# Gate and up products of the first tile made inside the attention stage, with the setup reordered

**Trace summary.** The page is one execution under the profiler, slowest core; times in us unless marked ns, Lnnn a source line. Parts: engine busy times, 40 slices in busy tenths (PEclk is TensorE's granted clock), DMA queues, the critical chain, the costliest instruction groups (busy, mean ns, idle before and its releaser), DMA issues.

```text
span 1382.9 us, 21752 instructions
## 1 busy us (share of the span) xinstructions
PE 1306.0 (94%) x7803; PEld 969.6 (70%) x7803; DVE 1118.5 (81%) x2496; ACT 271.5 (20%) x461; POOL 732.7 (53%) x703
## 2 busy tenths in 40 slices
PE   6769999888999999999999999999999999999998
PEld 4545454445777777777777777777777777778876
DVE  3998888778888878888778888778888778888845
ACT  3336666653100000000000000000000000000015
POOL 4656656556555556565555555465555555554200
PEclk9979999977999999999999999999999999999999
DMA  9222222211333323333323343223443323433303
GB/s 217 40 67 50 49 48 49 49 18 32 88 93 92 83 56 84 89 95 89 77 64 86 88 92 89 79 63 84 91 94 82 77 64 86 94 82 78 77 1 122
DMA packets 94064, 105.68 MB, mean 76 GB/s; under 512 B 43965, under 2 KB 48837, under 8 KB 93958
## 3 DMA queue, kind: packets, MB, share of 16 engines
q1 hardware_dynamic: 67908, 96.45, 24.6%
q0 software_dynamic: 22016, 2.86, 6.5%
q10 hardware_dynamic: 4034, 4.98, 1.2%
HBM read 99.32 MB, written 4.90 MB: 75 GB/s over the span
## 4 chain that ended last, share of the span: by engine, by line
PE 77%; DVE 14%; issue 4%; ACT 3%; SPq 1%; DMA 1%; DVEq 0%; ACTq 0%
PE cand L547 42%; PE bank L547 35%; DVE one_hot L889 4%; DVE work L873 2%; DVE work L1133 1%; DVE chosen L907 1%; ACT L345 1%; DMA book_in<-in_L_ffn_codebook 1%; DVE x L873 1%; DVE prod L873 1%; ACT work L345 0%; DVE h L1124 0%; DVE small L873 0%; SPq L257 0%; DVE stats_in L1059 0%
## 5 line engine op out<-in xcount | busy, mean ns | idle before, releaser
L324 POOL DMA_INDIRECT stage_down<-in_L_ffn_codebook,idx_down x688 | 730.6, 1062 | 556.0 <-DMA stage_down<-in_L_ffn_codebook,idx_down 372.5
L547 PE MATMUL cand<-one_hot,book 128*128 128x512 f32 (+1 forms) x2816 | 719.3, 398 | 22.1 <-DVE one_hot L889 21.7
L547 PEld LDWEIGHTS cand<-one_hot,book 128*128 128x128 f32 x2816 | 526.2, 190 | 171.2 <-DVE one_hot L889 37.7
L889 DVE TENSOR_SCALAR one_hot<-bc,low_of 128x512 fp32r<-128x512 uint16 (+1 forms) x1408 | 587.0, 478 | 0.4 <-DVE sinp L873 0.2
L907 DVE SCALAR_TENSOR_TENSOR chosen<-bc,high_of,cand 128x512 f32<-128x512 uint16 (+1 forms) x352 | 257.6, 732 | 152.0 <-PE cand L547 151.0
L547 PE MATMUL bank<-x1t_hi,w 128*128 128x512 f32 (+1 forms) x704 | 240.6, 398 | 1.3 <-DVE w L873 1.3
L547 PEld LDWEIGHTS bank<-x1t_hi,w 128*128 128x128 f32 (+1 forms) x704 | 129.1, 185 | 36.0 <-issue 7.3
L547 PE MATMUL bank<-x1t_lo,w 128*128 128x512 f32 (+1 forms) x352 | 139.8, 397 | 0.0
L378 ACT ACTIVATE w<-bank 128x128 fp32r<-128x128 f32 (+1 forms) x88 | 24.0, 273 | 452.6 <-PE bank L547 452.5
L547 PE MATMUL bank<-chosen,adder 128*32 128x128 f32 (+1 forms) x2816 | 93.4, 273 | 0.7 <-DVE chosen L907 0.7
L547 PEld LDWEIGHTS bank<-chosen,adder 128*32 128x32 f32 x2816 | 70.2, 109 | 31.6 <-issue 30.6
(11 more groups left out here) (177 smaller groups left out, 745.3 us busy)
## 6 DMA issues: line engine op xcount, KB each, us to landing
bc<-index_parts SPq DMA_DIRECT2D x320, 256.0 KB, 3.2
stage_down<-in_L_ffn_codebook,idx_down POOLq DMA_INDIRECT x688
bc<-index_parts_rest SPq DMA_DIRECT2D x32, 192.0 KB, 3.2
x<-in_L_attn_x ACTq DMA_DIRECT2D x4, 1024.0 KB, 9.5
out_x<-x SPq DMA_DIRECT2D x16, 256.0 KB, 2.0
index_parts<-parts_t SPq DMA_DIRECT2D x20, 32.0 KB, 1.9
w_in<-in_L_attn_W ACTq DMA_DIRECT2D x2, 256.0 KB
idx_down<-in_L_ffn_idx_down SPq DMA_DIRECT2D x1, 344.0 KB, 7.2
```

Of the source, the lines that this page charges most:

```text
L324: pool.indirect_dma_start(stage_down[k % RING][:, q, j * CS:(j + 1) * CS], None, a["L0_ffn_codebook"], bass.IndirectOffsetOnAxis(ap=idx_do ...
L547: return pe.matmul(dst, lhs, rhs, start=start, stop=stop)
L889: done = v.tensor_scalar(one_hot[quad % 2][:, q, 0:nw], bc[quad % BCS][:, 0:nw], low_of[:, q:q + 1], None, ALU.is_equal)
```

**Starting point.**

- time, median of 3 runs: 1384.27 us (1382.73 to 1384.82)
- time of the profiled execution: 1384.85 us
- its span: 1382.9 us
- TensorE busy: 1306.0 us (94%)
- VectorE busy: 1118.5 us (81%)
- ScalarE busy: 271.5 us (20%)
- GpSimd busy: 732.7 us (53%)
- granted TensorE clock, mean: 0.978

**Computes.**

```python
def _L0_attn_ref(x, ...):
    h = x @ Win.T + bin
    for each of 4 layers:
        y = silu(layernorm(h, l1w, l1b))
        y = sconv(y, phazor, last_conv)      # decaying complex scan along the tokens
        h = h + y * sc_lin
        y = silu(layernorm(h, l2w, l2b) @ W1.T + b1) @ W2.T + b2
        h = h + y
    return layernorm(h, lnl_w, lnl_b) @ Wout.T + bout

def _L0_ffn_ref(x, codebook, idx_gate, idx_up, idx_down):
    Wg = codebook[idx_gate].reshape(1376, 512)
    Wu = codebook[idx_up].reshape(1376, 512)
    Wd = codebook[idx_down].reshape(512, 1376)
    return (silu(x @ Wg.T) * (x @ Wu.T)) @ Wd.T

x = _layernorm(x + _L0_attn_ref(x, ...))
x = _layernorm(x + _L0_ffn_ref(x, ...))
```

**Patch.** In the last three slots of the attention stage TensorE makes the gate and up products of the first tile for the chunks 0, 1 and 2 of x1, and ScalarE and VectorE make the activations of two of them there; the quads of these slots use one candidate bank instead of two, since another holds the up product. The first tile of the gated net then has 20 quads and the products of one chunk; later tiles get 31 or 32 quads. In setup the codebook is loaded in one transfer with rows that lie together and earlier in the order, the chunks 1 to 3 of x are loaded later and from another queue, the split of the indices is copied by ScalarE instead of VectorE, the phases are brought back to length one at every second doubling instead of every one, and the doublings, one-hots and choices stand in a new order. In the attention slots the table of the reciprocal root is loaded right after the Silu that ends the slot, and the two matmuls for the mean squares use 64 rows instead of 128, one the lower and one the upper.

```diff
+    AHEAD_CHUNKS = 3
+    FIRST_QUADS = 20
...
+    def ahead_of(k):
+        return AHEAD_CHUNKS if k == 0 else 0
...
-        return quad % 3 if quad < first else (quad - first) % 2 if quad < AHEAD_QUADS else (quad - AHEAD_QUADS) % 3
+        if AHEAD_QUADS - AHEAD_CHUNKS <= quad < AHEAD_QUADS:
+            return 0
+        return quad % 3 if quad < first else (quad - first) % 2 if quad < AHEAD_QUADS else (0, 2, 1)[(quad - AHEAD_QUADS) % 3]
...
-            count = min(most - first, -(-(ALL_QUADS - first) // left))
+            count = min(most - first, -(-(ALL_QUADS - first) // left)) if n else FIRST_QUADS
...
+        def up_bank(k, c):
+            return cand[1] if k == 0 and c < AHEAD_CHUNKS else bank[1]
+        def project_bank(tile):
+            return bank[tile % 2] if tile < 2 * TPC else bank[1]
...
-            for half in range(2):
-                sp.dma_start(book_in[:, 8 * half:8 * half + 8, :, :],
-                             a["L0_ffn_codebook"][half * CB // 2:(half + 1) * CB // 2, :].rearrange("(h k p) e -> p h k e", k=LT, p=P)
-                             ).then_inc(s["book_in"], 16)
-            for quad in range(BCS):
-                spread_parts(quad)
...
             sp.dma_start(raw[:, 1:FULL, JG:JP], ig[P:last, :].rearrange("(k p) j -> p k j", p=P)).then_inc(s["index_in"], 16)
             sp.wait_ge(s["idx_cleared"], 1)
             sp.dma_start(raw[0:REST, FULL, 0:JG], iu[last:INNER, :]).then_inc(s["index_in"], 16)
             sp.dma_start(raw[0:REST, FULL, JG:JP], ig[last:INNER, :]).then_inc(s["index_in"], 16)
+            load_x(1)
+            for quad in range(BCS):
+                spread_parts(quad)
+            for c in range(2, NC):
+                load_x(c)
...
-            load_x(0)
+            act.dma_start(x[:, 0:TPC, :], x_in[:, 0:TPC, :]).then_inc(s["x_in0"], 16)
...
+            act.dma_start(book_in[:, :, :, :], a["L0_ffn_codebook"].rearrange("(k p h) e -> p k h e", k=LT, p=P)).then_inc(s["book_in"], 16)
             act.dma_start(bout_row[:, :], a["L0_attn_bout"].rearrange("(o v) -> o v", o=1)).then_inc(s["bout_in"], 16)
-            for c in range(1, NC):
-                load_x(c)
...
+            act.wait_ge(s["mag_made"], 1)
+            act.activation(cols[:, :, DECAY], small[:, 9, :], ACT.Tanh).then_inc(s["phase_tanh"], 1)
+            act.wait_ge(s["idx_bits"], 1)
+            act.activation(idx_low[:, 1:TILES, :], low_i[:, 1:TILES, :], ACT.Copy)
+            act.wait_ge(s["idx_bits"], 2)
+            act.activation(idx_high[:, 1:TILES, :], high_i[:, 1:TILES, :], ACT.Copy).then_inc(s["idx_split"], 1)
+            act.preload_act_table(ACT.Abs_reciprocal_sqrt)
...
-            act.wait_ge(s["mag_made"], 1)
-            act.activation(cols[:, :, DECAY], small[:, 9, :], ACT.Tanh).then_inc(s["phase_tanh"], 1)
...
+                if t - ITEMS - 4 >= 0:
+                    silu(0, P, t - ITEMS - 4)
...
+                if t + 1 < ITEMS + 2:
+                    act.preload_act_table(ACT.Abs_reciprocal_sqrt)
...
+                if t - ITEMS - 4 >= 0:
+                    act.wait_ge(s["hn_made"], NC)
+                    product_hi(0, P, t - ITEMS - 4)
...
+                    pe.wait_ge(s["product"], AHEAD_CHUNKS)
+                if quad == AHEAD_QUADS + 1:
                     pe.wait_ge(s["x1_lo"], NT)
...
+            pe.wait_ge(s["rows_in"], 16 * ROW_DMAS)
+            pe.wait_ge(s["x_kept"], 2)
+            pe.transpose(bank[2][:, 0:ROWS], rows[:, :], ident[0:ROWS, 0:ROWS]).then_inc(s["rows_turned"], 1)
...
-            pe.wait_ge(s["rows_in"], 16 * ROW_DMAS)
-            pe.wait_ge(s["w_kept"], 4)
-            pe.transpose(bank[2][:, 0:ROWS], rows[:, :], ident[0:ROWS, 0:ROWS]).then_inc(s["rows_turned"], 1)
-            pe.wait_ge(s["cols_made"], 1)
-            pe.wait_ge(s["w_kept"], 5)
+            pe.wait_ge(s["w_kept"], 6)
...
-            pe.wait_ge(s["w_kept"], 6)
             mm(bank[1][0:1, :], last_cols[0:D, 1:2], woutt[0:D, :]).then_inc(s["bout_sum"], 1)
+            candidates(0)
             pe.wait_ge(s["b1_made"], 1)
             h_in(0, bank[2])
-            candidates(0)
...
-            pe.wait_ge(s["layer_made"], 1)
...
-                    pe.wait_ge(s["x_added"], tile - 1)
+                    pe.wait_ge(s["x_added"], tile - 1 if tile < 2 * TPC else tile)
...
-                mm(bank[tile % 2][:, :], hn[c % 2][:, (tile % TPC) * P:(tile % TPC + 1) * P], woutt[:, :]).then_inc(s["attn_out"], 1)
+                mm(project_bank(tile)[:, :], hn[c % 2][:, (tile % TPC) * P:(tile % TPC + 1) * P], woutt[:, :]).then_inc(s["attn_out"], 1)
...
+            def hidden(k, n, c, share, shares):
+                done = NC * k + c
+                count = 2 * KT * 3
+                for m in range(share * count // shares, (share + 1) * count // shares):
+                    is_up, (q, part) = m // (KT * 3), divmod(m % (KT * 3), 3)
+                    first, last = m % (KT * 3) == 0, m % (KT * 3) == KT * 3 - 1
+                    wt = w[(k * GROUPS + (q if is_up else KT + q)) % WRING]
+                    dst, made, seen = (up_bank(k, c), "up_made", "product") if is_up else (bank[0], "gate_made", "gate_silu")
+                    if m == 0 and c == 0:
+                        pe.wait_ge(s["picked_lo"], (k + 1) * GROUPS)
+                    if m == 0 and k == 0:
+                        pe.wait_ge(s["x1_lo"], (c + 1) * TPC)
+                    if first and done:
+                        pe.wait_ge(s[seen], done)
+                    if first and not done:
+                        pe.wait_ge(s["x_added"], 2 * TPC)
+                        pe.wait_ge(s["chosen_made"], cand_freed_by(AHEAD_QUADS + 2) + 1)
+                    if first and done == AHEAD_CHUNKS:
+                        pe.wait_ge(s["x_added"], NT)
+                    now = mm(dst[0:n, :], wt[:, part // 2, 0:n], (x1t_hi, x1t_lo, x1t_hi)[part][c][:, q, :], first, last)
+                    if last:
+                        now.then_inc(s[made], 1)
...
+                if t == 1:
+                    pe.wait_ge(s["layer_made"], 1)
...
-                    mm(bank[1][:, :], mean_p[:, :], sq1).then_inc(s["var1"], 1)
+                    mm(bank[1][:, :], mean_p[0:D, :], sq1[0:D, :]).then_inc(s["var1"], 1)
...
-                    mm(bank[2][:, :], mean_p[:, :], sq2[t % 2]).then_inc(s["var2"], 1)
+                    mm(bank[2][:, :], mean_p[D:P, :], sq2[t % 2][D:P, :]).then_inc(s["var2"], 1)
...
+                if t - ITEMS - 3 >= 0:
+                    hidden(0, P, t - ITEMS - 3, 0, 1)
...
-                    if 1 <= slot <= NC * shares:
-                        c, share = divmod(slot - 1, shares)
+                    c, share = divmod(slot - 1 + ahead_of(k) * shares, shares)
+                    if slot and c < NC:
                         hidden(k, P, c, share, shares)
...
+            v.wait_ge(s["book_in"], 16)
+            for q in range(LT):
+                link(v.tensor_copy(book[0][:, q, :].rearrange("p (e h) -> p h e", e=CS), book_in[:, q, :, :]))
+                tt(book[1][:, q, :].rearrange("p (e h) -> p h e", e=CS), book_in[:, q, :, :],
+                   book[0][:, q, :].rearrange("p (e h) -> p h e", e=CS).bitcast(F32), ALU.subtract).then_inc(s["book_made"], 1)
...
+            v.wait_ge(s["index_in"], 64)
+            v.tensor_scalar(by_quad(low_i, 1, TILES), strided(raw, 1, TILES), HIGH.bit_length() - 1, None, ALU.logical_shift_right
+                            ).then_inc(s["idx_bits"], 1)
+            v.tensor_scalar(by_quad(high_i, 1, TILES), strided(raw, 1, TILES), HIGH - 1, None, ALU.bitwise_and).then_inc(s["idx_bits"], 1)
...
-            def unit(k, x0, y0):
-                tt(S[0], x0, x0, ALU.mult)
-                link(tt(S[1], y0, y0, ALU.mult))
+            def over(n, count):
+                return small[:, n:n + 1, :].to_broadcast([P, count, L])
+            def unit(k):
+                link(tt(small[:, 0:2, :], small[:, 10:12, :], small[:, 10:12, :], ALU.mult))
                 link(tt(S[4], S[0], S[1], ALU.add))
                 link(v.tensor_scalar(S[0], S[4], -0.5, 1.5, ALU.mult, ALU.add))
-                tt(cosp[:, :, k], x0, S[0], ALU.mult)
-                link(tt(sinp[:, :, k], y0, S[0], ALU.mult))
-            tt(S[10], S[5], S[3], ALU.mult)
-            link(tt(S[11], S[6], S[3], ALU.mult))
-            unit(0, S[10], S[11])
-            one_hots(1)
-            choose(0)
+                link(tt(pair[:, k, :, :], small[:, 10:12, :], over(0, 2), ALU.mult))
+            link(tt(small[:, 10:12, :], small[:, 5:7, :], over(3, 2), ALU.mult))
+            unit(0)
...
-                tt(S[0], cosp[:, :, k], cosp[:, :, k], ALU.mult)
-                tt(S[1], sinp[:, :, k], sinp[:, :, k], ALU.mult)
-                link(v.scalar_tensor_tensor(S[11], cosp[:, :, k], 2.0, sinp[:, :, k], ALU.mult, ALU.mult))
-                link(tt(S[10], S[0], S[1], ALU.subtract))
-                unit(k + 1, S[10], S[11])
```

(160 more changed lines are left out.)

15 lines of the change are left out of this document (6 added, 9 removed).

**After the run.** New time over old: 1.0017, so close to no change.

The changed kernel takes 1388.13 us in the median (1384.65 to 1390.72) against 1385.66 us for the kernel before, measured beside it (1382.73 to 1390.50). The ratio is 1.0017, with a 95% interval of 1.0012 to 1.0023: slightly slower. The profiled executions took 1385.78 us after and 1384.85 us before.

What follows compares the result with a forecast made beforehand. The prediction saw TensorE time to recover in three stretches and none in the gated net, with VectorE's list bounding setup. It summed 14 + 5 + 10 = 29 us, 1384.3 - 29 = 1355.3 us, range 1342 to 1368.

Steps and rivals of the forecast that it cites:

- both large parts of the forecast: The setup gain of 14 us and the last attention slots' gain of 10 us.
- Setup, forecast 14 us: Up to 90 us: 9 us from the earlier start and 5 from VectorE's shorter list.
- The first half of the step: Setup: an earlier codebook lets phases and index split run from 10 to 25 us; copies move to ScalarE, half the renormalisations go.
- VectorE's list sets the end of setup: From 25 to 90 us VectorE is busy 61 of 65 us and TensorE 45, so VectorE was taken as the bound.
- The attention slots, forecast 5 us: Attention slots: an early table load and half the rows of the mean products were to recover 5 us.
- The third of the idle time: Attention slots: TensorE is busy 156 of 170 us; perhaps a third of the 14 us idle comes back, 5 us.
- The last slots, forecast 10 us gained: From 302 to 342 us: moved products fill free TensorE time; 10 us taken, allowing for VectorE, projection bank and table swaps.
- 28.7 us that leave the first tile: Three chunks, 72 matmuls of 0.398 us, leave the gated net's first tile and enter the last slots.
- the 15.5 us counted as free: From 302 to 342 us TensorE's work is about 24.5 us at full clock, leaving at best 15.5 us to gain.
- The strongest way to end slower: Products lengthen the last slots by 28.7 us, setup gains nothing, tiles wait for weights: about 1388 us; slower had 0.03.
- setup held up by x: In the slower case, setup gains nothing because it is short of x, which now comes later.
- waits for weights in the tiles: In the slower case, late quads of the tiles make TensorE wait for weights at some tile starts.

**Why the prediction was wrong.**

1355 us were forecast, 1388.1 came: no gain at all, and 0.17% slower than before (ratio 1.0017, interval 1.0012 to 1.0023). **The main cause: both large parts of the forecast went by how busy an engine was, and not by the order of the engines' lists. SyncE's order kept setup as long as it was, and TensorE's own order made the last attention slots longer.** The products that were moved into the last attention slots stand there as a block ahead of the chain; with that move alone undone the kernel took 1382.1 us, 6.0 less, and with most of the moved products spread between the projections 1377.3 us, 10.8 less. And the shorter setup of VectorE ended in a wait for index broadcasts that stood too late in SyncE's list; with three of these moved forward, and nothing else, it took 1377.8 us, 10.3 less.

**Setup, forecast 14 us, came to nothing.** The first half of the step held: VectorE began early (10.2 us busy from 10 to 25 us instead of 2.7) and had less to do (47.4 us from 25 to 90 us instead of 61.0). The step that failed is "VectorE's list sets the end of setup", taken as if it stayed true after the list had been cut. Behind it stood a second chain that ended at almost the same time: TensorE turns the indices of a tile, ScalarE copies them, SyncE writes them out, and the broadcast of the next quad stands in SyncE's list behind those writes. The broadcast of quad 8, the first one of the attention stage, was issued at 82.0 us, against 81.8 before. Before, VectorE was still doubling its tables and building what follows from them; after, it waited 3.9 and 7.5 us, and the choice of quad 8 ended at 91.9 us against 91.7. With two broadcasts moved forward it ended at 86.0 us with a wait of 5.8 us left; with three, at 81.6 us with none. That is 10 of the 14 us forecast: the missing condition was the order of SyncE's list, and what became of the other 4 us stays open.

**The attention slots, forecast 5 us, came out at about that.** The 16 slots with two quads took 171.4 us (91.9 to 263.3) instead of 178.8, 7.4 us less; the next three slots gave 2.6 us back. That a table load lay on the chain is borne out by VectorE's waits from 100 to 262 us. The longest, before and after:

```profile
DVE work L873 <- ACT work L345: 16.7, 15, 1.1
```

```profile
DVE h L1177 <- PE bank L575: 14.0, 13, 2.1
```

The wait for ScalarE's reciprocal root, whose table load stood ahead of it, is gone, and a wait for TensorE of 14.0 us stands where there were 2.5 us. The third of the idle time that the forecast took back was a guess, so that the sum of 5 fits so well is in part luck. One cause of what was given back can be read: ahead of the mean products of the eighteenth slot TensorE waits 3.6 us for ScalarE's square (2.1 us before), because the table load, moved forward, now stands ahead of that square; ScalarE's timeline of the changed kernel:

```profile
266.25 1.28 ACT L507 ACT_TABLE_LOAD   x1
267.54 0.63 ACT L401 ACTIVATE work<-h 128x512 f32<-128x512 f32 x1
```

How much of the 7.4 us belongs to the table loads and how much to the products of 64 rows was not separated. The Trainium skill, in "ScalarE: Activation LUTs", section "What ACT_TABLE_LOAD costs", gives about 1283 ns for one load; the trace agrees with 1.28 us. The Trainium skill adds a drain of about 1380 ns there, which this trace does not show: the square begins 0.01 us after the load ends.

**The last slots, forecast 10 us gained, cost about 6.** A price was wrong, and the step that gave the gain failed.

First, the price of what was moved. 72 matmuls at 0.398 us were taken as 28.7 us that leave the first tile. 0.398 us is the time from start to end of one; in a stream the next starts sooner. A chunk's 24 matmuls ran from 349.03 to 354.60 us in the changed kernel, 0.232 us each, so 72 of them are worth 16.7 us. The Trainium skill makes the same difference in "TensorE: Matmul & The Clock Gate": the section "Single matmul latency" gives (398 + 512) / 2.4 = 379 ns for a single bf16 matmul of 512 columns at full clock, the section "Back-to-back issue gap" 512 / 2.4 + 2.5 = 216 ns for the isolated gap from one to the next, and about 131 ns for a stream of weight load and matmul. The trace has about 0.39 us and 0.232 us: a little longer than the first two, and the 131 ns are not seen here, where each matmul has its weight load. This price was not in the sum, which was bounded by the 15.5 us counted as free, but less could be returned than the forecast thought. The gated net returned 12.7 us of these 16.7. Part of the rest is seen in the first tile, which now has many quads without products beside them; TensorE's waits from 343 to 430 us, before and after:

```profile
PE cand L547 <- DVE one_hot L889: 1.4, 2, 1.3
```

```profile
PE cand L575 <- DVE one_hot L925: 4.3, 7, 1.2
```

Second, the step that failed: "at best 15.5 us are gained", of which 10 were taken. The forecast counted 15.5 us in which TensorE was idle (6.9 us) or at its lower clock (the rest), and let the products flow into them. But TensorE works its list in order, and its idle time there was in pieces of at most 2.1 us, more than half of them between projections that take turns with VectorE; the products were not put into these pieces but behind them, ahead of the transposes on which ScalarE and then VectorE wait. The blocks took 8.1 us (316.3 to 324.4), 7.9 us (337.4 to 345.2) and 5.6 us; the slots that hold them grew by 6.5, 7.2 and 4.6 us, 18.3 in all. VectorE stood idle for 4.6 and 4.4 us, in the main while the first two ran. These began at the lower clock: from 316.3 to 321.0 us the granted clock was 0.50, and after a first gap of 1.2 us the matmuls stood 0.43 us apart. At 0.232 us each a block would have taken 5.6 us, so some 2.4 us of each of the two come from that gap and from the lower clock (an estimate from these rows). With six products behind each projection instead of the block in the first two of the three slots, and all else as changed, the kernel took 1377.3 us, 10.8 less; these two slots then grew by 2.7 us instead of 13.7, and TensorE's granted clock from 313 to 349 us was 1.00 instead of 0.81. How the 10.8 us divide between the place and the clock was not separated.

So of the 29 us forecast, the 14 of setup were lost, 10 of them to SyncE's list, and the 10 of the last slots turned into a loss of some 6. The strongest way to end slower that the prediction named (products ahead of the next slot's chain, a setup that gains nothing, about 1388 us) is in its two main parts what happened, and a chance of 0.03 for ending slower was far too low. That its number is so near is luck: it had the last slots grow by 28.7 us where they grew by 18.3, had setup held up by x where it was the order of the index broadcasts, and counted on waits for weights in the tiles, which came to 2.2 us against 1.3 before.

**What to carry to other kernels.**

When the engine that bounds a stretch gets a shorter list, look for the chain behind it before counting the gain: here the order in one engine's list of transfers, for which nobody had waited before, took over at once. Idle time of an in-order engine can be filled only by work that stands in its list at the place where it idles; the same work a few instructions later is largely paid for, and makes the other engines wait besides. Price moved matmuls by the distance between their starts in a stream, not by the mean duration of one.

**What the runs showed of the hardware.**

In the blocks of products, matmuls of 128x512 follow each other every 0.23 us at the full clock, with a duration of 0.39 us each. From 316.3 to 321.0 us in the changed kernel, at a granted clock of 0.50, they stand 0.43 us apart (317.47 to 317.90 us, for one); from 349.0 to 354.6 us, at 1.00, 0.232 us. The granted clock in one and the same part of the program depended on where the work stood: 0.81 from 313 to 349 us with the block of products behind the projections, 1.00 with the products between them, at 31.3 and 33.7 us busy out of 36.
